# A gated cross-attention block on one core: the last weight piece's sums behind the last step's token sums

## The edit

GpSimd does the sums of the last piece (number 31) after the loop over the 64 steps, so behind the token sums of step 63 and not between those of step 62 and step 63. SyncE issues that piece's store after its own loop, behind the loads of units 11, 12 and 13 and the stores of step 63, and not in step 62 ahead of the loads of units 11 and 12. All other pieces stay where they were.

```diff
@@ SyncE
                     store_sums(s)
-                    if s % 2 == 0:
+                    if s % 2 == 0 and s + 2 < STEPS:
                         store_piece(s // 2)
-                    elif s + 1 < STEPS:
+                    elif s % 2 and s + 1 < STEPS:
                         load_piece((s + 1) // 2)
...
                     for n in EARLY_LOADS.get((p, j), ()):
                         load_o(n)
 
+            store_piece(STEPS // 2 - 1)
             for n in range(FIRST_LOAD, UNITS):
                 load_o(n)
@@ GpSimd
                 t_sums(s)
-                if s % 2 == 0:
+                if s % 2 == 0 and s + 2 < STEPS:
                     s_sums(s // 2)
+            s_sums(STEPS // 2 - 1)
             for s in range(STEPS, STEPS + 3):
                 t_sums(s)
```

## The program it belongs to

```python
def _L0_xattn_ref(hidden_states, key_value_states, attention_mask, position_bias, ln_weight, w_q, w_k, w_v, w_out):
    B, LQ, LK, D, H, DH = (2, 128, 128, 512, 32, 128)      # called with 8 sequences
    x = _rmsnorm(hidden_states, ln_weight)
    h_q = (x @ w_q.T).reshape(b, lq, H, DH)
    h_k = (key_value_states @ w_k.T).reshape(b, lk, H, DH)
    h_v = (key_value_states @ w_v.T).reshape(b, lk, H, DH)
    score = jnp.einsum('bqhd,bkhd->bhqk', h_q, h_k) + position_bias[None]
    score = softmax of score under the mask
    attn = jnp.einsum('bhqk,bkhd->bqhd', score, h_v).reshape(b, lq, H * DH)
    return hidden_states + attn @ w_out.T

x = x + jnp.tanh(g_xattn[0]) * _L0_xattn_ref(_layernorm(x), ctx_4096, ...)
x = x + jnp.tanh(g_ffn[0]) * _L0_ffn_ref(_layernorm(x), ...)   # a base layer and routed low-rank experts
```

## Baseline

| what | value |
|---|---|
| median of 3 runs | 825.57 us (824.78 to 827.47) |
| the profiled execution's own time | 826.02 us |
| its span | 824.1 us |
| PE busy | 814.4 us (99%) |
| DVE busy | 635.2 us (77%) |
| ACT busy | 495.7 us (60%) |
| POOL busy | 289.1 us (35%) |
| granted TensorE clock, mean | 0.999 |

### Profiler output for the unedited kernel

The page is one execution under the profiler, slowest core; times in us unless marked ns, Lnnn a source line. Parts: engine busy times, 40 slices in busy tenths (PEclk is TensorE's granted clock), DMA queues, the critical chain, the costliest instruction groups (busy, mean ns, idle before and its releaser), DMA issues.

```text
span 824.1 us, 13080 instructions
## 1 busy us (share of the span) xinstructions
PE 814.4 (99%) x4318; PEld 692.9 (84%) x4318; DVE 635.2 (77%) x985; ACT 495.7 (60%) x1156; POOL 289.1 (35%) x309
## 2 busy tenths in 40 slices
PE   8999999999999999999999999999999899999998
PEld 7787887888888888888888888888888788887886
DVE  5976477557888888788888877987878677789676
ACT  4546655447666766666676666666677577666201
POOL 0213230002455365564654653644534300003230
PEclk9999999999999999999999999999999999999999
DMA  8465355688546664565566555645788899988002
GB/s 321 144 197 171 117 167 169 213 248 266 168 144 186 193 206 144 184 224 163 171 204 186 162 184 194 201 142 179 219 299 307 317 390 398 339 299 261 1 27 77
DMA packets 132594, 168.52 MB, mean 204 GB/s; under 512 B 9392, under 2 KB 84016, under 8 KB 132272
## 3 DMA queue, kind: packets, MB, share of 16 engines
q1 hardware_dynamic: 132528, 167.70, 62.3%
HBM read 111.04 MB, written 62.91 MB: 211 GB/s over the span
## 4 chain that ended last, share of the span: by engine, by line
PE 86%; DVE 6%; DMA 2%; ACT 2%; issue 2%; POOL 1%; SPq 0%; DVEq 0%; ACTq 0%; POOLq 0%
PE bank L327 69%; PE bank L1492 7%; PE bank L1509 6%; PE bank L1500 3%; DVE t_hl L998 1%; DMA raw_v<-in_w_v 1%; DVE s_hl L998 1%; DMA t_spill<-x_at 1%; DVE wv L998 1%; DVE stats L1002 1%; ACT t_hl L868 1%; ACT pr L857 0%; PE bank L1435 0%; POOL x_at L663 0%; PE bank L1579 0%
## 5 line engine op out<-in xcount | busy, mean ns | idle before, releaser
L327 PE MATMUL bank<-cb,wq 128*128 128x512 f32 x672 | 177.2, 399 | 0.0
L327 PE MATMUL bank<-xb,wq 128*128 128x512 f32 x672 | 177.2, 399 | 0.0
L327 PE MATMUL bank<-t_hl,s_hl 128*128 128x512 f32 x672 | 157.4, 392 | 2.6 <-DVE s_hl L998 2.6
L327 PE MATMUL bank<-wv,cb 128*128 128x512 f32 x672 | 154.6, 390 | 1.8 <-DVE wv L998 1.4
L327 PEld LDWEIGHTS bank<-wv,cb 128*128 128x128 f32 x672 | 125.5, 188 | 29.7 <-DVE wv L998 3.1
L327 PEld LDWEIGHTS bank<-t_hl,s_hl 128*128 128x128 f32 x672 | 124.8, 188 | 28.5 <-DVE s_hl L998 3.2
L652 POOL TENSOR_TENSOR bm<-bias_sb,mneg 128x512 f32<-128x512 f32 x64 | 75.1, 1173 | 202.8 <-DVE pr L1164 166.9
L327 PEld LDWEIGHTS bank<-cb,wq 128*128 128x128 f32 x672 | 121.8, 188 | 22.9
L327 PEld LDWEIGHTS bank<-xb,wq 128*128 128x128 f32 x672 | 121.7, 188 | 22.9
L857 ACT ACTIVATE pr<-pr,nmax 128x128 f32<-128x128 f32 x256 | 99.2, 394 | 8.8 <-DVE nmax L1166 8.8
L998 DVE TENSOR_TENSOR t_hl<-t_raw,t_hl 128x1024 fp32r<-128x1024 f32 x56 | 71.2, 1272 | 27.0 <-ACT t_hl L868 26.8
(11 more groups left out here) (158 smaller groups left out, 1176.5 us busy)
## 6 DMA issues: line engine op xcount, KB each, us to landing
t_raw<-t_spill SPq DMA_DIRECT2D x56, 512.0 KB, 5.9
v_spill<-stage SPq DMA_DIRECT2D x64, 256.0 KB, 3.1
raw<-in_w_qk SPq DMA_DIRECT2D x32, 512.0 KB, 5.7
v_sb<-v_spill SPq DMA_DIRECT2D x64, 256.0 KB, 3.1
s_raw<-s_spill SPq DMA_DIRECT2D x56, 256.0 KB, 6.0
t_spill<-x_at SPq DMA_DIRECT2D x48, 256.0 KB, 3.3
s_piece<-in_w_o SPq DMA_DIRECT2D x64, 128.0 KB, 3.5
s_spill<-s_piece SPq DMA_DIRECT2D x32, 256.0 KB, 3.6
```

Of the source, the lines that this page charges most:

```text
L327: mm = pe.matmul(dst, a, b, start=first and n == 0, stop=last and n == total - 1, skip_group_check=True)
```

## Timing with the edit

The edit hardly moved the run time (-0.2%).

The changed kernel takes 823.9 us (median of 16 runs, 822.18 to 824.66) against 825.04 us of the kernel before, run beside it; the ratio is 0.998, 95% interval 0.9973 to 0.9988, which is 1.65 us less (0.002 x 825.04); the two medians differ by 1.14 us. One of the 16 runs of the kernel before took 4714.81 us and is not in the ratio. A second series on another occasion gave 0.9977 (0.9967 to 0.9986). The profiled execution has a span of 821.1 us against 824.1.

The account below looks back on a forecast made before the run. TensorE was taken to set the pace, its only wait near the change, 2.57 us ahead of unit 10, bounding the gain; 825.57 - 2.4 = 823.2 us, range 822.2 to 825.4.

Parts of the forecast that it names:

- the outcome that had the highest chance: Whole kernel: time within 0.3% of before, chance 0.51, against 0.40 for faster by over 0.3% and 0.09 for slower.
- The predicted chain: Ahead of unit 10: piece sums (4.5 us), step 63's token sums, ScalarE's copy and split, VectorE's end at 647.25 us.
- The estimate that each of the two token sums takes 2.0 to 2.3 us: GpSimd, step 63: sums sharing time with VectorE's splits take 2.0 to 2.3 us each instead of 1.3, ending about 640.4.
- the prediction's two arguments: GpSimd's order lets unit 10 be split at 644.6 us; SyncE's order lets loads of units 11 to 14 arrive early enough.
- The way to slower: Unit 15's weight load behind the later store: issued at 655, 6 us later, stalls about 5 us, giving 828; slower 0.09.
- The term of 2.4 us: TensorE's wait ahead of unit 10: nearly all of its 2.57 us goes, so 2.4 us are taken off.

## Afterwards

### Why the prediction was right

The main cause of the measured gain: with the last piece's sums behind the token sums of step 63, and the piece's store behind the loads of units 11 to 13, TensorE no longer waits ahead of output unit 10. That wait was 2.57, 1.33 and 1.76 us in three traces of the kernel before and is absent in two traces of the changed kernel; the time fell by 1.65 us (ratio 0.998, 0.9973 to 0.9988; by 1.14 us between the two medians), and by the same share within the intervals in a second series (0.9977). This is within 0.3%, the outcome that had the highest chance.

The predicted chain was the right one. GpSimd's four sums of the piece, 4.5 us, stood ahead of the token sums of step 63; ScalarE's copy of step 63 waited for these, and its split of unit 10 stood behind the copy. In the changed kernel ScalarE's copy waits for TensorE instead, and unit 10 is split at 643.1 us, before TensorE is through with unit 9. From the start of step 62's token sum to the end of step 63's second one GpSimd took 8.7, 10.1 and 9.0 us in three traces of the kernel before, and 6.8 and 5.7 us in two of the changed kernel: 3.0 us less in the mean, where the prediction had 2.7 (640.4 and not 643.08). The sum ended still earlier than forecast, at 638.0, because GpSimd happened to begin 3.1 us earlier in that execution.

The estimate that each of the two token sums takes 2.0 to 2.3 us beside VectorE's splits, and not 1.3, held for one: they took 1.6 and 2.3.

Both halves of the change are needed, as the prediction's two arguments (GpSimd's order for unit 10, SyncE's order for units 11 to 14) implied. With GpSimd's half alone the kernel took 0.39% more than before: unit 10 came in time, and TensorE waited 3.19 us for unit 11, whose load stood behind the piece's store until 643.96. With SyncE's half alone it took 0.25% more: the wait for unit 10 stayed, at 2.83 us, and TensorE's mean granted clock was 0.997 or 0.998 in seven of ten runs, which took 2.0 us more than the other three.

The way to slower, that the later store holds up unit 15's weight load until 655 us, did not come about: that load went out at 648.16, 2.8 us behind the unit's tokens, and TensorE had no wait for it.

What was off is a size. The term of 2.4 us, what the change was to win, took the wait of one trace, 2.57 us, for the wait of every execution. Over three traces of the kernel before, TensorE's waits behind 630 us were 2.57, 1.33 and 2.03 us (1.76 for unit 10 and 0.27 for unit 7), 1.98 us in the mean. The prediction also had no price for the new place of the piece's sums, beside VectorE's splits of units 8 to 11: in the two traces of the changed kernel TensorE begins units 8 and 11 late by 0.4 to 0.5 us in sum. TensorE's own way through this stretch holds both: from the start of step 63's score matmuls to the start of the block of 72 matmuls behind the output product it took 108.55, 107.54 and 108.16 us before and 106.21 and 106.46 us after, 1.75 us less in the mean. This agrees with the 1.65 to 1.9 us of the two series (0.0020 and 0.0023 of 825).

The predicted 823.2 us was 0.7 us below the 823.9 measured, and some of that nearness is luck: it starts from 825.57 us, the median of three runs, and the kernel before took 825.04 beside the changed one. What differs between executions of the kernel before is, first of all, when GpSimd may begin: it waits for the store of a token sum, which took 4.29, 5.84 and 6.28 us to land. With one unit's loads moved from before that store to behind it, GpSimd began 3.7 us after its issue, the wait for unit 10 was 0.93 us, and the kernel took 0.12% less than before (0.02% to 0.22%). In these four traces the wait grows with the landing. The landing is not all: with the piece's store moved alone it took 4.70 us and the wait was 2.83 us, 1.07 us of it because VectorE's last low part of unit 10 ran beside a GpSimd sum (1.75 us and not 0.68). How the waits are spread over all the timed runs, no trace shows.

### What to carry to other kernels

Where two in-order engines hand each other work, a late item must be moved behind the urgent ones on both: moved on GpSimd alone it held SyncE, and the loads behind it, longer (0.39% slower), and moved on SyncE alone it left the wait where it was (0.25% slower). A wait whose chain began with a DMA landing had another length in each of three executions (1.33 to 2.57 us), so its size in one trace is not yet its worth: take two or three traces of the kernel before where a forecast hangs on it. And compare where the same matmuls start, not only the idle times: a late start of 0.3 us showed as no idle time at all.

### What the runs showed of the hardware

GpSimd and VectorE slow each other down. Form view of DVE's low parts in the changed kernel from 635 to 645 us, where GpSimd is busy for 9.8 of the 10 us (columns: busy us, mean ns):

```profile
L1000 DVE TENSOR_TENSOR t_hl<-t_raw,t_hl 128x1024 fp32r<-128x1024 f32 x4 | 7.6, 1893 | 0.0
L1000 DVE TENSOR_TENSOR s_hl<-s_raw,s_hl 128x512 fp32r<-128x512 f32 x3 | 3.7, 1221 | 0.0
```

The same in the kernel before from 655 to 665 us, where GpSimd does nothing:

```profile
L998 DVE TENSOR_TENSOR t_hl<-t_raw,t_hl 128x1024 fp32r<-128x1024 f32 x4 | 4.9, 1226 | 3.9 <-ACT t_hl L868 3.9
L998 DVE TENSOR_TENSOR s_hl<-s_raw,s_hl 128x512 fp32r<-128x512 f32 x3 | 2.0, 683 | 0.0
```

A low part takes 1.9 us in the mean instead of 1.2, and a token sum on GpSimd up to 2.3 us instead of 1.3. The Trainium skill, "GPSIMD Engine Reference", section "Specifications", says that GpSimd's SBUF interfaces are shared with VectorE and that VectorE's instructions with two SBUF inputs contend there; the low parts are such, and the trace agrees. The price is nearly all hidden behind TensorE in the changed kernel, with no room left: VectorE is busy for all 15 us from 635 to 650, and units 8 and 11 begin late by 0.1 to 0.4 us each.

The length of one wait of TensorE did not by itself decide its clock. Behind 2.83 us of idling, with SyncE's half alone, the granted clock fell to 0.50, the 1.2 GHz level, though it was still 1.00 during the wait, and was back at 1.00 from 652 us on; behind 3.19 us, with GpSimd's half alone, it stayed at 1.00 in the profiled execution, as it did behind the 2.57 us of the kernel before. But over all runs the clock fell more often in the kernels with the longer waits: the mean granted clock of a run was 0.998 or less in seven of ten runs with either half alone, in three of the 38 of the kernel before that have it on record, and in none of 26 of the changed kernel. With SyncE's half alone the seven took 2.0 us more than the other three; with GpSimd's half alone they took no more (828.4 and 829.0 us in the mean). Where the clock fell is shown for one of these runs only. So a wait of this length can cost its own time or 1.7 us more.
